# First expert products for four batches, computed inside the second pass of a fused Mamba and soft-MoE kernel

**Profile.** One profiled execution on the slowest core, in us unless ns is written; L12 is line 12 of the kernel. 1 busy time (PEld: TensorE's weight loads), 2 busy tenths in 40 slices (PEclk: granted clock), 3 DMA queues, 4 the chain that ended last, 5 costly groups with the idle time before them and its releaser, 6 DMA issues.

```text
span 229.5 us, 4239 instructions
## 1 busy us (share of the span) xinstructions
PE 208.5 (91%) x1575; PEld 150.0 (65%) x1575; DVE 138.8 (60%) x364; ACT 120.3 (52%) x264; POOL 60.8 (26%) x147
## 2 busy tenths in 40 slices
PE   3898988996789899998996799989999999999995
PEld 2544565665458695565664478776774947759995
DVE  3795869799899966878889784730040220402663
ACT  2869898531557875699530666647417053270000
POOL 6443886015632401886015610000000000000000
PEclk9999997999999999999999999999999999999999
DMA  6404000300320000000600000005222142200122
GB/s 186 118 4 140 1 0 5 94 3 0 124 106 3 0 0 0 4 0 2 188 0 1 0 3 0 0 3 171 60 57 80 49 121 64 69 26 0 49 69 69
DMA packets 15344, 10.72 MB, mean 47 GB/s; under 512 B 1773, under 2 KB 13654, under 8 KB 15326
## 3 DMA queue, kind: packets, MB, share of 16 engines
q1 hardware_dynamic: 15100, 10.31, 14.9%
q10 hardware_dynamic: 226, 0.16, 0.3%
HBM read 9.34 MB, written 1.07 MB: 45 GB/s over the span
## 4 chain that ended last, share of the span: by engine, by line
PE 71%; DVE 11%; ACT 10%; DMA 3%; issue 2%; POOL 1%; ACTq 1%; DVEq 0%
PE bank L577 30%; PE bank L922 12%; PE bank L904 11%; PE bank L761 4%; PE bank L814 3%; PE bank L750 2%; DVE xcT L1310 2%; ACT zsT L1067 2%; PE bank L829 2%; DMA vec_nat<-ffn_slot_norm_gamma_dram 1%; ACT xhT L1073 1%; PE bank L835 1%; PE bank L860 1%; PE bank L883 1%; ACT L1067 1%
## 5 line engine op out<-in xcount | busy, mean ns | idle before, releaser
L1445 DVE TENSOR_TENSOR eo<-bank,seg_e 128x512 f32<-128x512 f32 x8 | 5.5, 692 | 47.9 <-PE bank L922 47.9
L922 PEld LDWEIGHTS bank<-w_sb,zsT 128*64 128x64 f32 x256 | 27.8, 137 | 3.0 <-issue 3.0
L922 PE MATMUL bank<-w_sb,zsT 128*64 128x128 f32 x256 | 28.8, 273 | 0.0
L922 PE MATMUL bank<-w_sb,xcT 128*64 128x128 f32 x256 | 28.8, 273 | 0.0
L922 PEld LDWEIGHTS bank<-w_sb,xcT 128*64 128x64 f32 x256 | 27.8, 137 | 0.0
L904 PE MATMUL bank<-slotsT,w_sb 128*128 128x512 f32 (+1 forms) x64 | 26.1, 558 | 0.2 <-ACT zsT L1141 0.2
L1141 ACT ACTIVATE zsT<-bank,vecT 128x512 f32<-128x512 f32 x16 | 10.7, 687 | 24.9 <-PE bank L904 24.9
L577 PE MATMUL bank<-xnT,winT 128*128 128x512 f32 x48 | 23.0, 607 | 0.7 <-ACT BT L1054 0.7
L490 POOL TENSOR_TENSOR root<-root,neg_half 128x2 f32<-128x2 f32 (+1 forms) x24 | 20.3, 847 | 2.0
L904 PEld LDWEIGHTS bank<-slotsT,w_sb 128*128 128x128 f32 x64 | 11.4, 190 | 12.6 <-issue 12.1
L1310 DVE SCALAR_TENSOR_TENSOR xcT<-bank,convw,xcT 128x510 f32<-128x510 f32 (+2 forms) x24 | 17.3, 736 | 3.6 <-ACT xcT L1051 3.3
(11 more groups left out here) (165 smaller groups left out, 423.7 us busy)
## 6 DMA issues: line engine op xcount, KB each, us to landing
w_sb<-in_L_ffn_w_dram SPq DMA_DIRECT2D x16, 256.0 KB, 2.9
mods_bc<-mod_dram SPq DMA_DIRECT2D x4, 320.0 KB, 3.6
xin<-in_L_attn_x_dram SPq DMA_DIRECT2D x4, 256.0 KB, 3.1
out_dram<-x1tok SPq DMA_DIRECT2D x16, 64.0 KB, 1.5
mods_bc<-mod_dram SPq DMA_DIRECT2D x4, 192.0 KB, 3.2
seg_e<-mod_dram SPq DMA_DIRECT2D x1, 512.0 KB, 3.4
eo<-in_L_attn_in_proj_w_dram SPq DMA_DIRECT2D x1, 384.0 KB, 4.2
eo<-in_L_wmod_dram SPq DMA_DIRECT2D x1, 256.0 KB, 5.1
```

Of the source, the lines that this page charges most:

```text
L922: q = nc.tensor.matmul(o[j * S:(j + 1) * S, tile_cols(b)], act_h[j][k // 2][:, k % 2, at:at + S], w2_sb[j][:, k, :], start=k == 0 and b == ...
```

**Starting point.**

| what | value |
|---|---|
| median of 3 runs (lowest to highest) | 234.22 us (234.08 to 236.19) |
| the profiled execution's own time / its span | 231.47 us / 229.5 us |
| PE (TensorE products) busy | 208.5 us, 91% |
| DVE (VectorE) / ACT (ScalarE) / POOL (GpSimd) busy | 138.8 / 120.3 / 60.8 us |
| share of PE in the chain that ended last | 71% |
| mean granted TensorE clock | 0.993 |
| gelu, L1141, 128x512, 16 listed | mean 687 ns |
| first product of the experts, L904 | 26.1 us busy |
| second product, L922 (two groups) | 28.8 us busy each |

**Reference program.**

```
logits   = einsum('bnd,esd->bnes', xn, sn)
dispatch = softmax(logits, axis=1)                        # over the tokens
combine  = softmax(logits.reshape(b, n, e*s), axis=-1)    # over the slots
slots    = einsum('bnd,bnes->besd', xn, dispatch)
h   = gelu(einsum('besd,edh->besh', slots, w1) + b1)      # 128 -> 512
eo  = einsum('besh,ehd->besd', h, w2) + b2                # 512 -> 128
out = einsum('bmd,bnm->bnd', eo.reshape(b, e*s, 128), combine)
x   = x + gb * out
```

**Modification.** For experts 2 and 3 (the pair `it` = 1) and the four batches of the first pass, the first product is computed in the second pass: expert 2 between the first transpose and the first logits of half 0 (turn 100.5), expert 3 just before the first logits of half 1 (turn 104.5). Each is four products of 128x256 into two PSUM banks of its half, the banks into which that half's logits are written next. ScalarE copies the two banks to rows that are no longer used (turns 97.5 and 101.5 of its own list), and the logits wait for these copies. `w1` of the two experts is loaded once more, into other dead rows. In the expert stage `hidden(1)` computes the other four batches alone, and each gelu of that pair becomes two of half the width: the first reads the copied rows, the second the bank.

```diff
+            for j in range(2):
+                wait(sp, xnT_ps, j, PASSES - 1)
+                sp.dma_start(w1_ahead[j], w1[AHEAD + j:AHEAD + j + 1, :, :]...).then_inc(w1_ahead_in[1][j], 16)
             for j in range(2):
                 load_w1(j, 0)
...
                         wait(pe, seg_done, j, it)
+                        if it == PASSES - 1:
+                            wait(pe, pre_done, j, 0)
...
+            def ahead_hidden(j):
+                def visit():
+                    wait(pe, seg_done, j, PASSES - 1)
+                    for i in range(2):
+                        wait(pe, slotsT_done, i, 0)
+                    wait(pe, w1_ahead_in, j, 0)
+                    for k in range(HC):
+                        q = mm(bank[4 * j + 2 + k // 2][:, tile_cols(k % 2, AHEAD_B * S)], w1_ahead[j][:, tile_cols(k)],
+                               slotsT[:, AHEAD + j, 0:AHEAD_B, :].rearrange("p b s -> p (b s)"))
+                        if k % 2:
+                            q.then_inc(pre_ps[1][j], 1)
+                return visit
...
-                                       (124, early_hidden)])
+                                       (100.5, ahead_hidden(0)), (104.5, ahead_hidden(1)), (124, early_hidden)])
...
-                    b0 = EARLY if it == 0 and j == 0 else 0
+                    e = it * 2 + j
+                    b0 = EARLY if e == 0 else AHEAD_B if e in (AHEAD, AHEAD + 1) else 0
...
+            def copy_ahead(j):
+                def visit():
+                    for n in range(HC // 2):
+                        wait(act, pre_ps, j, 0, n + 1)
+                        if j == 0:
+                            wait(act, basis_done, n, PASSES - 1)
+                        A(pre[j][n], bank[4 * j + 2 + n][:, :], ACT.Copy).then_inc(pre_done[1][j], 1)
+                return visit
...
-                                        (10, copy_wo), (11, copy_sn), (13, lambda: rsm_rows(1).then_inc(s_act0, 1))])
+                                        (10, copy_wo), (11, copy_sn), (13, lambda: rsm_rows(1).then_inc(s_act0, 1)),
+                                        (97.5, copy_ahead(0)), (101.5, copy_ahead(1))])
...
             def gelus(it):
...
-                        wait(act, hid_ps, j, it, k + 1)
+                        o, at = act_h[j][k // 2][:, k % 2, :], 0
                         if it:
                             act.wait_ge(eo_ps, 2 * it)
+                        if e in (AHEAD, AHEAD + 1):
+                            at = AHEAD_B * S
+                            A(o[:, 0:at], pre[j][k // 2][:, tile_cols(k % 2, at)], ACT.Gelu, bias=b1_of[k])
+                        wait(act, hid_ps, j, it, k + 1)
+                        A(o[:, at:], bank[k][:, at:], ACT.Gelu, bias=b1_of[k]).then_inc(gelu_done[1][j], 1)
```

More of the change, by code:

```diff
@@ L274, in bass_adaln_mamba_softmoe_kernel @@
         b2_bc = seg_e[0][:, 2, :].rearrange("p (m d) -> p m d", d=P)
+        AHEAD, AHEAD_B = 2, B // 2
+        w1_ahead = [t[:, :, :].rearrange("p t d -> p (t d)") for t in xntok]
+        pre = [t[:, :, :].rearrange("p t d -> p (t d)") for t in xin], [t[:, :] for t in xnT]
+        w1_ahead_in = sem("w1_ahead_in", 16)
+        pre_ps = sem("pre_ps", HC // 2)
+        pre_done = sem("pre_done", HC // 2)
         w1_in = sem("w1_in", 16)
@@ L415, in load_w2 @@
                              ).then_inc(w2_in[1][j], 16)
+            for j in range(2):
+                wait(sp, xnT_ps, j, PASSES - 1)
+                sp.dma_start(w1_ahead[j], w1[AHEAD + j:AHEAD + j + 1, :, :].rearrange("o d h -> d (o h)")
+                             ).then_inc(w1_ahead_in[1][j], 16)
             for j in range(2):
@@ L905, in hidden @@
                                          slotsT[:, it * 2 + j, b0:, :].rearrange("p b s -> p (b s)"),
-                                         start=b0 == 0, stop=True, skip_group_check=True).then_inc(hid_ps[1][j], 1)
+                                         start=e > 0, stop=True, skip_group_check=True).then_inc(hid_ps[1][j], 1)
             def outputs(it):
@@ L1131, in _ @@
             pipeline(act, visits, once=[(1, scale_win), (2, slot_squares), (4, unit_slots), (5, small_rows),
-                                        (10, copy_wo), (11, copy_sn), (13, lambda: rsm_rows(1).then_inc(s_act0, 1))])
+                                        (10, copy_wo), (11, copy_sn), (13, lambda: rsm_rows(1).then_inc(s_act0, 1)),
+                                        (97.5, copy_ahead(0)), (101.5, copy_ahead(1))])
             def gelus(it):
                 for j in range(2):
+                    e = it * 2 + j
+                    b1_of = [vecT[:, RB1 + e * HC + k:RB1 + e * HC + k + 1] for k in range(HC)]
                     for k in range(HC):
-                        wait(act, hid_ps, j, it, k + 1)
+                        o, at = act_h[j][k // 2][:, k % 2, :], 0
                         if it:
                             act.wait_ge(eo_ps, 2 * it)
-                        A(act_h[j][k // 2][:, k % 2, :], bank[k][:, :], ACT.Gelu,
-                          bias=vecT[:, bass.ds(it * 2 * HC + (RB1 + j * HC + k), 1)]).then_inc(gelu_done[1][j], 1)
+                        if e in (AHEAD, AHEAD + 1):
[3 more added lines that the diff above has]
+                        A(o[:, at:], bank[k][:, at:], ACT.Gelu, bias=b1_of[k]).then_inc(gelu_done[1][j], 1)
             for it in range(E // 2):
```

**Estimate beforehand.** PE was taken to set the pace in both stages, with ScalarE's gelus and `w2` loads bounding the shortened expert stage. A 4.2 us price less a 3.1 us gain gave +1.1 us: 235.3 us, range 233.0 to 236.8.

**Outcome.** The kernel now needs 0.83% more time.

| | median, us | runs | lowest to highest |
|---|---|---|---|
| before | 233.25 | 20 | 230.46 to 236.19 |
| changed | 234.15 | 20 | 231.93 to 235.78 |

The ratio is 1.0083, 95% interval 1.0058 to 1.0108: 0.8% slower, about 1.9 us. It counts only those executions of each kernel that lie within 1.5% of its fastest, and so it is larger than the ratio of the medians above, which differ by 0.9 us. The forecast was 235.3 us, 1.1 us slower than before, in a range of 233.0 to 236.8; it was counted from a median of 234.22 us in three runs.

A forecast was written before the change was run, and what follows sets the result against it.

The forecast's parts named there:

- The price: Second pass: eight 256-wide products add 3.4 us to PE, plus new waits; first logits of half 1 come 4.2 us late.
- new waits for ScalarE's copies: Second pass: logits wait about 1 us each time for two 0.60 us copies; in half 1 `xn2T`'s copy adds 0.4 us.
- No recovery: Behind the first logits of half 1, the chain stays on PE almost without gaps until 150 us; nothing is made up.
- The gain: Expert stage: `hidden(1)` at half width takes 4.0 us instead of 7.07 us, 3.1 us gained.
- the width of the gelus: Expert stage: two gelus of 0.3 to 0.35 us per chunk; fifth chunk lets `outputs(1)` start about 3.6 us after `outputs(0)`.
- The load of `w2` as the other bound: Expert stage: issued when `outputs(0)` ends, second load 0.5 us later, 3.1 us to land: 3.6 to 4.2 us.
- The sum: Whole kernel: +4.2 us price less 3.1 us gain gives +1.1 us, 235.3 us.
- the waits of 0.5 and 1.2 us: PE waits before half 0's logits and the next half's transpose; if filled, price falls to about 1.7 us, time to 232.8.

**Why the prediction was right, and where a term was off.**

The main cause of the outcome: moving eight products of 128x256 from the expert stage into the second pass gave 2.7 us there and cost 4.3 us here, and 3.5 us of the cost was not the work but the place that it was given, where PE waited for ScalarE's copies while other waits just ahead stood unfilled. With the price alone (products, copies and waits in the second pass, expert stage as before) the `combine` started 4.3 us later by the trace, counted from a common product ahead of the changed stage, and the kernel was timed at a ratio of 1.029 and, in a second timing, 1.017; with the gain alone (expert stage as changed, products ahead left out) it started 2.7 us earlier, timed at 0.993. The changed kernel has both, and was timed at 1.0083.

- **The price, forecast as 4.2 us: 4.2 us at the first logits of half 1, 4.3 us at the start of `hidden(1)`.** The forecast had new waits for ScalarE's copies come on top of the products' own time, and so they did. The logits must wait for two copies of a bank (0.8 us of waiting for half 0), and ScalarE copies the transposed tokens of half 1 only behind its two copies (1.0 us of waiting). Without copies and waits, but with all products in place, the delay was 2.0 us. With products and copies a few turns earlier, where PE had waits of 1.3 and 1.0 us and ScalarE 7 us of idle time, it was 0.8 us. So the same work and copying cost 4.3 or 0.8 us, by their place.
- **No recovery, as forecast.** From the late logits to the expert stage the chain stays on PE, and the 4.2 us are still 4.3 there.
- **The gain, forecast as 3.1 us: 2.7 us.** The term that was off is the width of the gelus. A gelu of 256 columns was put at 0.3 to 0.35 us; in the chain the pair takes 0.40 and 0.36 us, 0.76 for each chunk, so the fifth chunk is there 4.2 us after the start and the stage takes 4.32 us, where 4.0 was forecast. Alone, a gelu of 512 columns took 687 ns on average before and one of 256 columns 460 to 520 ns now; half the width is far from half the time. The Trainium skill has the rule in "ScalarE: Activation LUTs", section "What ACT_TABLE_LOAD costs": an activation with a bias column takes about 280 ns and 0.833 ns for each element, and two in a row overlap by about 93 ns. An estimate by it for 256 columns is 493 ns, or 400 in a row; the trace agrees, with 460 to 520 ns for one and 360 to 400 in a row.
- **The load of `w2` as the other bound, forecast at 3.6 to 4.2 us after the start of the stage: about 3.3 us in the changed kernel, 3.7 us with half of the gelus left out.** In the changed kernel it landed before the fifth gelu ended, at 4.2 us, and held nothing. With half of the gelus left out, the stage took 3.86 us in one execution: PE's own eight products ended at 3.65 us, and the last 0.2 us are put down to the load, as nothing else was left to wait for. So leaving out half of the gelus was worth 0.46 us, and right behind them lie PE's own products and the load.
- **The sum, forecast as +1.1 us: +1.6 us by the trace, ratio 1.0083 by the timing (about 1.9 us).** The gain's 0.4 us too many is most of the difference. The absolute time, 234.15 us, lies 1.2 us below the forecast of 235.3; 1.0 us of that is the start, as the forecast counted from 234.22 us, a median of three runs, and twenty runs of the kernel before gave 233.25.

One thing was misread, without harm to the number: the waits of 0.5 and 1.2 us, ahead of the first logits of half 0 and of the next transpose, were named as those that the moved work could fill, and two others of 1.3 and 1.0 us a few microseconds earlier, ahead of the output projections, were passed over. They are what the earlier turns used.

**What to carry to other kernels.**

Work moved into a busy stage costs its own time less the waits that it fills, and plus the waits that it makes. Look in the trace for the waits by their place in the engine's order, put the work ahead of them, and put a copy that frees its bank where the copying engine is idle, not between a transposed tile and the product that needs it. When a stage is cut to half its columns, work out the bounds that come up behind it: a smaller instruction that takes more than its share of the time (here 460 to 520 ns for half of what took 687), and loads that the old length hid.

**What the runs showed of the hardware that was not expected.**

A gelu of 256 columns that reads SBUF took 0.50 to 0.52 us by the ScalarE timeline of the changed kernel, one that reads PSUM 0.46 to 0.49 us; this is small, but all eight pairs show it.

And two executions may differ by microseconds ahead of any changed stage: a product just ahead of it, used above as the mark to count from, lay between 117.80 and 120.29 us in the eight traces, more than the change was worth. Most of it is the granted TensorE clock. In four traces (the changed kernel, the first timing of the price alone, the gain alone, and the kernel without copies) the clock between 58 and 62 us was 0.57 to 0.63, so for most of that time at 1.2 GHz, and the two logits products there took 2.6 to 3.7 us; in the other four it was 1.00, at 2.4 GHz, and they took 2.0. From a product near 46 us to the mark the four slower ones took 72.9 to 73.2 us, the others 71.5. Those others had their lower clock at 35 to 38 us (0.62 to 0.76) instead. Just before, from 56 to 58 us, PE was mostly idle either way: it was busy for 0.55 us in the first trace of the price alone, where the clock then fell, and for 0.40 us in the second, where it did not. Why it falls at one place or the other is open. So a single span would have told little, and positions counted from the mark told nearly all.
